# A recommendation tower: the transposed embeddings x0t made by TensorE and ScalarE instead of by eight DMAs and VectorE

**Profiler page.** The page is one execution under the profiler, slowest core; times in us unless marked ns, Lnnn a source line. Parts: engine busy times, 40 slices in busy tenths (PEclk is TensorE's granted clock), DMA queues, the critical chain, the costliest instruction groups (busy, mean ns, idle before and its releaser), DMA issues.

```text
span 1320.1 us, 19472 instructions
## 1 busy us (share of the span) xinstructions
PE 1280.2 (97%) x5072; PEld 955.9 (72%) x5072; DVE 998.4 (76%) x2501; ACT 932.0 (71%) x3298; POOL 980.9 (74%) x871
## 2 busy tenths in 40 slices
PE   1899999999999999999999999999999999999998
PEld 0567777777787777777787777777778777777787
DVE  3678888888628888888835888888882788888880
ACT  1568777777637877877736777778772788777791
POOL 7668888888728888888854888888882688888570
PEclk9999999999999999999999999999999999999999
DMA  5622222222201222222202122222220222222100
GB/s 170 199 71 72 70 66 51 51 57 71 69 24 49 72 71 72 72 71 70 61 16 70 44 52 56 69 70 72 72 72 5 67 72 71 70 62 50 36 1 1
DMA packets 158510, 83.71 MB, mean 63 GB/s; under 512 B 121727, under 2 KB 126911, under 8 KB 158144
## 3 DMA queue, kind: packets, MB, share of 16 engines
q1 hardware_dynamic: 148160, 79.84, 21.4%
q0 software_dynamic: 10240, 2.64, 2.3%
HBM read 75.85 MB, written 3.94 MB: 60 GB/s over the span
## 4 chain that ended last, share of the span: by engine, by line
PE 94%; POOL 2%; SPq 2%; DMA 1%; issue 1%; ACT 0%; DVE 0%; POOLq 0%
PE y_ps L408 22%; PE y_ps L412 22%; PE y_ps L409 22%; PE x_ps L398 14%; PE gram_ps L421 5%; PE y_ps L429 5%; POOL rows L340 2%; PE y_ps L449 1%; PE y_ps L445 1%; PE y_ps L440 1%; DMA blocks<-x0t 1%; SPq L252 0%; PE y_ps L437 0%; PE y_ps L436 0%; SPq L271 0%
## 5 line engine op out<-in xcount | busy, mean ns | idle before, releaser
L535 ACT ACTIVATE sums<-y_ps,x0t 128x128 f32<-128x128 f32 x3072 | 863.9, 389 | 253.8 <-PE y_ps L412 248.0
L357 POOL TENSOR_TENSOR sums<-sums 128x512 f32<-128x512 f32 x512 | 662.5, 1294 | 245.9 <-ACT sums L535 229.9
L629 DVE SCALAR_TENSOR_TENSOR sums<-y_ps,x0t,sums 128x128 f32<-128x128 f32 x2048 | 572.8, 344 | 257.6 <-PE y_ps L412 255.7
L408 PE MATMUL y_ps<-k_hi,x_hi 128*128 128x512 f32 x1280 | 612.2, 478 | 0.8 <-ACT x_hi L518 0.8
L412 PE MATMUL y_ps<-k_hi,x_lo 128*128 128x512 f32 x1280 | 506.1, 395 | 0.0
L409 PE MATMUL y_ps<-k_lo,x_hi 128*128 128x512 f32 x1280 | 505.6, 395 | 0.0
L340 POOL DMA_INDIRECT rows<-in_tables,idx x320 | 311.4, 973 | 58.6 <-issue 48.6
L408 PEld LDWEIGHTS y_ps<-k_hi,x_hi 128*128 128x128 f32 x1280 | 241.2, 188 | 105.3 <-issue 52.5
L409 PEld LDWEIGHTS y_ps<-k_lo,x_hi 128*128 128x128 f32 x1280 | 242.1, 189 | 100.1 <-issue 51.2
L412 PEld LDWEIGHTS y_ps<-k_hi,x_lo 128*128 128x128 f32 x1280 | 241.1, 188 | 57.4 <-DVE x_lo L614 0.4
L398 PE MATMUL x_ps<-pairs,w 120*128 120x512 f32 x448 | 232.0, 600 | 32.3 <-DVE pairs L600 32.3
(11 more groups left out here) (35 smaller groups left out, 187.7 us busy)
## 6 DMA issues: line engine op xcount, KB each, us to landing
pairs<-x_rows SPq DMA_DIRECT2D x224, 240.0 KB
xa<-x_rows SPq DMA_DIRECT2D x32, 240.0 KB
rows<-in_tables,idx POOLq DMA_INDIRECT x320
blocks<-x0t SPq DMA_DIRECT2D x256, 10.0 KB
x_rows<-rows SPq DMA_DIRECT2D x192, 20.0 KB, 1.7
gram<-in_k_t SPq DMA_DIRECT2D x1, 2560.0 KB, 11.6
k_sb<-in_k_t SPq DMA_DIRECT2D x1, 2560.0 KB
xq<-x_rows SPq DMA_DIRECT2D x128, 16.0 KB
```

The costliest lines, as they stand in the source:

```text
L357: nc.gpsimd.tensor_tensor(sums[:, j % 2, 1], sums[:, j % 2, 1], sums[:, j % 2, place(s)], ALU.add).then_inc(terms_added, 1)
L408: nc.tensor.matmul(ps[:, :], x1_hi[:, g % 2, n], k1_hi[:, k], start=True, stop=False)
L535: ins = nc.scalar.activation(weighted[:, o], y[:, o], ACT.Copy, scale=x0t[:, g % 2, j, m:m + 1])
L629: ins = nc.vector.scalar_tensor_tensor(acc[:, o], y[:, o], x0t[:, g % 2, j, m:m + 1], acc[:, o], ALU.mult, ALU.add)
```

**Timings so far.**

- time, median of 3 runs: 1321.67 us (1319.44 to 1321.89)
- the profiled execution: 1321.89 us, span 1320.1 us
- granted TensorE clock, mean: 0.997
- TensorE busy (matmul): 1280.2 us, 97%
- TensorE weight loads: 955.9 us, 72%
- VectorE busy: 998.4 us, 76%
- ScalarE busy: 932.0 us, 71%
- GpSimd busy: 980.9 us, 74%
- chain that ended last: TensorE 94%, GpSimd 2%, SyncE's queue 2%, DMA 1%

**Computes.**

```python
e = stack([tbl_m[ids[:, m]] for m in range(40)], axis=1)      # 1024 x 40 x 16, float32
x = e
for k in (k0, k1, k2):                                        # k0: 128x40x40; k1, k2: 128x128x40
    x = einsum('bhd,bmd,ohm->bod', x, e, k)
    outputs.append(sum(x, axis=-1))
z = concatenate(outputs, axis=1)                              # 1024 x 384
h = maximum(concatenate([z, dense_ctx], axis=1) @ W_top1 + b_top1, 0)
h = maximum(h @ W_top2 + b_top2, 0)
y = h @ W_top3
```

**Modification.**

`xq`, its eight DMAs a group and VectorE's transpose are gone. TensorE transposes the four 128-column slices of `xa` (120 partitions) against an identity of 120x120 into the bank `x1_ps`, after slot 3 of the group before; ScalarE copies every third column of the result (40 of 120) to `x0t`, which is now 40 wide. The identity is loaded at the start by three small DMAs into a zeroed tile. The first product of the first layer, which writes the same bank, waits for that copy.

```diff
--- before.py
+++ after.py
@@ -88,7 +88,7 @@
 
 SUM_AT = 4
 GRAM_AT = 4
-X0T_SLOT = 27
+X0T_SLOT = 3
 LOOKUPS = [2, 4, 4]
 
 
@@ -154,19 +154,17 @@
         b1_sb, b2_sb = sb("b1_sb", [128, H1 // 128]), sb("b2_sb", [128, H2 // 128])
         dense_sb = sb("dense_sb", [128, QB])
         mask = sb("mask", [128, TB])
+        ident = sb("ident", [PR, PR])
 
         starts = sb("starts", [128, LM], i32)
         ids_sb, idx = sb("ids_sb", [128, 2, LM], i32), sb("idx", [128, 2, LM], i32)
         rows = sb("rows", [128, 2, LM, D])
 
         xa = sb("xa", [PR, GN])
-
-
-        xq = sb("xq", [128, 2, NT, 32])
         pairs = sb("pairs", [PR, NP, GN])
 
         x1_hi, x1_lo = sb("x1_hi", [O, 2, GN], f32r), sb("x1_lo", [O, 2, GN], f32r)
-        x0t = sb("x0t", [128, 2, NT, 64])
+        x0t = sb("x0t", [128, 2, NT, M])
         sums = sb("sums", [128, 2, NSUM + NA, MC * O])
         x2 = sb("x2", [128, 2, O])
         blocks = sb("blocks", [128, 2, NT, TB, M1])
@@ -193,7 +191,7 @@
         ids_loaded = [sem(f"ids_loaded{e}") for e in range(2)]
         gathered = [sem(f"gathered{e}") for e in range(2)]
         rows_stored = [sem(f"rows_stored{e}") for e in range(2)]
-        xa_loaded, xq_loaded, zeroed = sem("xa_loaded"), sem("xq_loaded"), sem("zeroed")
+        xa_loaded, zeroed = sem("xa_loaded"), sem("zeroed")
         rot_loaded = [sem(f"rot_loaded{c}") for c in range(NP)]
         blocks_loaded = [sem(f"blocks_loaded{e}") for e in range(2)]
         dense_loaded, out_stored = sem("dense_loaded"), sem("out_stored")
@@ -207,6 +205,7 @@
         pairs_ready = sem("pairs_ready")
         x1_made = sem("x1_made")
         x1_hi_ready, x1_lo_ready, z0_ready = sem("x1_hi_ready"), sem("x1_lo_ready"), sem("z0_ready")
+        x0t_made = sem("x0t_made")
         x0t_ready = sem("x0t_ready")
 
         made = sem("made")
@@ -251,16 +250,6 @@
                                       runtime_checks=r.runtime_checks)
                     sp.dma_start(pairs[:, c, :], windows).then_inc(rot_loaded[c], 16)
 
-            def load_xq(g):
-                if g > 0:
-                    sp.wait_ge(x0t_ready, g)
-                at = slice(g * GB, (g + 1) * GB)
-                for half, (first, fields) in enumerate(((0, 32), (32, M - 32))):
-                    r = x0_rows[first:first + fields, at, :].rearrange("m b d -> m (b d)"
-                                                                       ).rearrange("m (j q i) -> q m j i", q=4, i=32)
-                    for q in range(4):
-                        sp.dma_start(xq[32 * q:32 * q + fields, half], r[q]).then_inc(xq_loaded, 16)
-
             def load_blocks(g):
 
                 sp.wait_ge(x0t_ready, g + 1)
@@ -268,7 +257,7 @@
                     sp.wait_ge(gram_made, (g - 1) * NT)
                 for b in range(TB):
                     n = slice(b * D, (b + 1) * D)
-                    sp.dma_start(blocks[n, g % 2, :, b, 0:M], x0t[n, g % 2, :, 0:M]).then_inc(blocks_loaded[g % 2], 16)
+                    sp.dma_start(blocks[n, g % 2, :, b, 0:M], x0t[n, g % 2]).then_inc(blocks_loaded[g % 2], 16)
 
             def store_rows(g):
                 sp.wait_ge(gathered[g % 2], dmas(g, LM))
@@ -287,13 +276,14 @@
             sp.dma_start(k1_raw, k1_t).then_inc(k1_loaded, 16)
             sp.dma_start(mask[:, :], block_mask).then_inc(small_loaded, 16)
             sp.wait_ge(zeroed, 3)
+            for r in range(RC):
+                at = slice(r * M, (r + 1) * M)
+                sp.dma_start(ident[at, at], identity).then_inc(small_loaded, 16)
             store_rows(0)
             load_x0(0)
-            load_xq(0)
             load_ids(2)
             store_rows(1)
             load_x0(1)
-            load_xq(1)
             sp.dma_start(k2_sb[:, :, :], k2_t).then_inc(late_loaded, 16)
             sp.dma_start(w1_sb[:, :, :], w1_z).then_inc(late_loaded, 16)
             sp.dma_start(w1d_sb[0:F_DENSE, :], w1_dense).then_inc(late_loaded, 16)
@@ -312,7 +302,6 @@
                 if g + 2 < NG:
                     store_rows(g + 2)
                     load_x0(g + 2)
-                    load_xq(g + 2)
                 if g + 1 < NG:
                     load_blocks(g + 1)
                 if g > 0 and g % QG == 0:
@@ -372,7 +361,7 @@
 
             nc.gpsimd.memset(blocks[:, :, :, :, :].rearrange("n e j b m -> n (e j b m)"), 0.0
                              ).then_inc(blocks_zeroed, 1)
-            pool.wait_ge(small_loaded, 16)
+            pool.wait_ge(small_loaded, (1 + RC) * 16)
             pool.wait_ge(blocks_zeroed, 1)
             for e in range(2):
                 nc.gpsimd.tensor_copy(blocks[:, e, :, :, M:M1],
@@ -392,12 +381,22 @@
                     wait_taken(pe, MADE[PLACE[what] - YB])
 
             def first_layer(g, c):
-                if c == 0 and g > 0:
-                    pe.wait_ge(z0_ready, g)
+                if c == 0:
+                    pe.wait_ge(x0t_ready, g + 1)
                 pe.wait_ge(pairs_ready, g * NP + c + 1)
                 ins = nc.tensor.matmul(x1_ps[:, :], w0[:, c, :], pairs[:, c, :], start=c == 0, stop=c == NP - 1)
                 if c == NP - 1:
                     ins.then_inc(x1_made, 1)
+
+            def transpose_x0(g):
+
+                if g > 0:
+                    pe.wait_ge(z0_ready, g)
+                pe.wait_ge(xa_loaded, (g + 1) * 16)
+                for j in range(NT):
+                    ins = nc.tensor.transpose(x1_ps[:, j * PR:(j + 1) * PR], xa[:, j * 128:(j + 1) * 128],
+                                              ident[:, :])
+                ins.then_inc(x0t_made, 1)
 
             def second_layer(g, s):
                 j, c = divmod(s, NC)
@@ -468,6 +467,8 @@
                             gram_of_tile(g, j - 2)
                         elif g > 0:
                             gram_of_tile(g - 1, j + 2)
+                    if g + 1 < NG and s == X0T_SLOT:
+                        transpose_x0(g + 1)
                     if g + 1 < NG and s in P_SLOTS:
                         first_layer(g + 1, P_SLOTS.index(s))
                     for kind, q, o in top_after(g, s):
@@ -487,6 +488,8 @@
                         if kind == "out":
                             make_out(q)
 
+            pe.wait_ge(small_loaded, (1 + RC) * 16)
+            transpose_x0(0)
             pe.wait_ge(w0_ready, 1)
             for c in range(NP):
                 first_layer(0, c)
@@ -523,6 +526,15 @@
                     act.wait_ge(pairs_ready, g * NP)
                 nc.scalar.activation(xa_ps[0:PR, :], xa[:, :], ACT.Copy).then_inc(xa_kept, 1)
 
+            def keep_x0t(g):
+
+                act.wait_ge(x0t_made, g + 1)
+                if g > 1:
+                    wait_taken(act, ("y", g - 2, VEC[-1]))
+                    act.wait_ge(blocks_loaded[g % 2], dmas(g - 2, TB))
+                transposed = x1_ps[:, 0:NT * PR].rearrange("n (j m r) -> n j m r", j=NT, r=RC)
+                nc.scalar.activation(x0t[:, g % 2], transposed[:, :, :, 0], ACT.Copy).then_inc(x0t_ready, 1)
+
             def weight_chunk(g, s):
                 j, c = divmod(s, NC)
                 y = bank_of(("y", g, s))
@@ -565,6 +577,8 @@
                         weight_chunk(g, s)
                     if g + 1 < NG and s == XA_SLOT:
                         keep_xa(g + 1)
+                    if g + 1 < NG and s == X0T_SLOT:
+                        keep_x0t(g + 1)
                     if c == GRAM_AT + 1:
                         if j > 1:
                             keep_gram(g, j - 2)
@@ -578,6 +592,7 @@
             act.wait_ge(k1_loaded, 16)
             nc.scalar.activation(k1_hi[:, :], k1_raw, ACT.Copy).then_inc(k1_hi_ready, 1)
             keep_xa(0)
+            keep_x0t(0)
             round_x1(0)
             for g in range(NG):
                 group(g)
@@ -599,16 +614,6 @@
                 dve.wait_ge(rot_loaded[c], g * 16 + 16)
                 nc.vector.tensor_tensor(pairs[:, c, :], pairs[:, c, :], xa_ps[0:PR, :], ALU.mult).then_inc(pairs_ready, 1)
 
-            def transpose_x0(g):
-
-                dve.wait_ge(xq_loaded, (g + 1) * 8 * 16)
-                if g > 1:
-                    wait_taken(dve, ("y", g - 2, VEC[-1]))
-                    wait_taken(dve, ("y", g - 2, SCA[-1]))
-                    dve.wait_ge(blocks_loaded[g % 2], dmas(g - 2, TB))
-                nc.vector.transpose(x0t[:, g % 2].rearrange("n j (h i) -> n h j i", i=32), xq[:, :, :, :]
-                                    ).then_inc(x0t_ready, 1)
-
             def low_x1(g):
                 dve.wait_ge(x1_hi_ready, g + 1)
                 nc.vector.tensor_tensor(x1_lo[:, g % 2], x1_ps[:, :], x1_hi[:, g % 2].bitcast(f32), ALU.subtract
@@ -650,14 +655,12 @@
                         sum_tile(g - 1, NT - 1)
                     if g + 1 < NG and s in PAIR_SLOTS:
                         pair_products(g + 1, PAIR_SLOTS.index(s))
-                    if g + 1 < NG and s == X0T_SLOT:
-                        transpose_x0(g + 1)
```

(3 more changed lines are left out.)

**Outcome.** New time over old: 1.0096, so slower.

The changed kernel takes 1334.09 us (median; 1332.07 to 1335.34) against 1321.2 us before: a ratio of 1.0096, 95% interval 1.0082 to 1.011, 0.96% slower. The profiled execution has a span of 1333.0 us, 12.9 us more than the one before.

The account below looks back on a forecast made before the run. TensorE was taken to bound the kernel nearly everywhere. 1321.7 us, plus 25 us for transposes, minus 3.3 us at the start, gave about 1343 us; range 1329 to 1366 us.

Parts of the forecast that it names:

- TensorE bounds the kernel and is paid in full: Mid-kernel: TensorE busy all 40 us of a 40 us stretch, so work moved onto it is paid in full once a group.
- taking the transpose from VectorE buys nothing: Each group: the removed VectorE transpose, about 0.44 us, lies off the path, so removing it saves nothing.
- 0.11 to 0.19 us an instruction: TensorE's transposes: 0.45 to 0.76 us a group with one instruction per transpose, 0.9 to 1.5 us with two.
- the 188 ns that a weight load lasts: TensorE's transposes: a fresh 128x128 weight load hides behind 512-column products but not fully behind 120 columns.
- about 0.10 us: TensorE's transposes: time for 120 columns at the plain f32 product's rate, taken to be less than the weight load.
- The term of 25 us: TensorE's four added transposes a group: likeliest 0.8 us, times 31 groups behind the start, +25 us.
- the lower end of the term: Low end for TensorE's added transposes over 31 groups: 14 us, with 47 us as the high end.
- the wait of 3.3 us for the first blocks transfer: At the start, 69.12 us: TensorE's wait should vanish without SyncE's xq issues ahead of the blocks transfers, -3.3 us.
- The ScalarE copy costs nothing: ScalarE, each group: one short copy of 160 elements fits its slack and is done before slot 7, adding no wait.

**Why the kernel became slower, and where the prediction was right or wrong.**

**Main cause: the transposes are TensorE work on an engine that never waits.** Before the change TensorE was busy 40.00 of 40.00 us in mid-kernel, and it is after. The four transposes a group cost 0.43 us of its time: the unchanged kernel with only these transposes added, their result unread, needs 321.62 us for eight groups instead of 318.17 us and 1332.1 us in all instead of 1321.76 us. With one transpose a group instead of four (`x0t` then lacks three of its four tiles) the changed kernel took 1325.5 us instead of 1334.09 us. 31 sets behind the start are 13.4 us. That TensorE bounds the kernel and is paid in full, and that taking the transpose from VectorE buys nothing, was predicted and held.

**The size of that term was wrong.** The prediction put a set at 0.8 us, 25 us in all, from an assumed 0.11 to 0.19 us an instruction and one or two instructions a transpose. It took the 188 ns that a weight load lasts as something that 120 streamed columns can't hide. Each transpose is one instruction, its weight load lasts 139 ns, and the loads overlap each other and the products: the transposes follow each other every 0.103 us. That is 0.86 ns a column, the rate of the plain f32 product, 0.216 us for 256 columns or 0.84 ns a column, which the prediction had worked out as "about 0.10 us" and then set aside for the longer load. 4 x 0.103 us was the right term. The term of 25 us was 11.6 us too high; 2.9 us that the prediction did not have, told below, worked the other way, so that the total of 1343 us was only 9 us over the measured 1334.09 us. That lay inside the range of 1329 to 1366 us; the 13.4 us lie just under the 14 us that it had as the lower end of the term.

The Trainium skill, on the page "TensorE: Matmul & The Clock Gate", Part 4: PE-mode transpose, gives about 390 ns for a 128x128 bf16 transpose in isolation and about 275 ns in one kernel's context; the trace's 266 ns from start to end, for f32 and 120 columns, is near the second. Taken as the cost of one, either the 275 or the 266 ns would give an estimate of 1.1 us a set, against 0.43 us measured; what counts when instructions queue is the distance of their starts. The Trainium skill, same page, section Terms, calls transpose mode 4 times faster for FP32. Here the gain over the plain f32 product is a factor of 2: one instruction instead of two, at the same time per column.

**The start: the predicted size, by luck.** The prediction let the wait of 3.3 us for the first blocks transfer vanish, as eight xq transfers no longer stand ahead of it. The wait did not vanish: it lasted 3.5 us. SyncE did begin to issue the blocks 5.8 us earlier, but its issues then took 8.79 instead of 5.98 us, and TensorE came 2.9 us earlier to the first Gram product (62.93 instead of 65.85 us): the rows of the second group were stored from 35.36 us on instead of 37.34 us, and the granted clock was 1.00 instead of 0.93 from 38 to 62 us. The Gram product started 2.7 us earlier all the same.

The start as a whole is 3.4 us shorter, but removing the transfers is not most of it. With them put back, unread, the changed kernel took 1335.34 us, only 1.25 us more, and still 2.7 us under what the transposes and the moved tiles should add (1321.76 + 13.4 + 2.9 us). The unchanged kernel with only the transposes added, and all its transfers, also came out 3 us under its sum (1332.1 us against 1321.76 + 13.4 us). Between two kernels with the old addresses and the same transposes the transfers made 2.5 us. Of what comes with the transposes, 0.43 us is known: one of the 31 sets falls into the wait for the blocks, which TensorE's work does not end. The rest stays open. In its trace the kernel with the transposes alone waits 1.2 us there instead of 3.3 us, and the clock behind the wait is 1.00 instead of 0.88; but the unchanged kernel at new addresses shows the same (1.17 us, 1.00) without a transpose, in an execution of 1322.02 us where its median was 1324.76 us. A single trace can't tell at the start what a change does from what one execution does.

**What the prediction did not have: about 3 us from the addresses of tiles.** Taking `xq` out, putting the identity in and narrowing `x0t` moved most tiles in SBUF. The fp32r products of 512 columns, three in every slot, then follow each other every 233.9 ns instead of 232.8 ns. The unchanged kernel with its tiles moved to the new addresses took 1324.76 us instead of 1321.59 us (ratio 1.0027, interval 1.0016 to 1.0038), with 0.65 us more in each eight groups, and the changed kernel with the old addresses took 1329.57 us instead of 1334.09 us, with 0.75 us less in each eight groups. That is 2.5 to 2.9 us over 31 groups.

**The ScalarE copy costs nothing,** as predicted: eight groups take 321.62 us with the copy and without it, at the same addresses. It lasts 0.38 us in a group of 40 us, in which ScalarE has 9 us of slack.

In sum, from the distances in the chain: 31 x 0.431 = 13.4 us for the transposes, 31 x 0.093 = 2.9 us for the addresses, and 3.4 us less at the start, which is what is left to the 12.9 us between the two profiled spans. These 3.4 us are a remainder; their parts are known only as far as said above.

**What to carry to other kernels.**

Where one engine is busy all the time, price a change by what it adds to that engine, and what it takes from the others at nothing. Take the price of a queued instruction from the distance between starts (here 0.103 us), not from how long it or its weight load lasts (266 and 139 ns): the row with the lengths gives no cost where lengths overlap. When a change adds, drops or resizes tiles, a control that does the old work at the new addresses tells the work from the placement.

**What the runs showed that was not expected.**

The distance between two fp32r products of 512 columns hangs on where tiles lie in SBUF. It even differs from slot to slot. From a slot's second product to its third, slots 11 and 16 stand at 229 to 230 ns in the three kernels with the addresses of before and in the one with only `pairs`, `x1_hi`, `x1_lo` and `x0t` moved back; in the four with new addresses they stand at 232 to 234 ns. In that one kernel, which ran once, the mean is 232.7 ns again. The Trainium skill, on the page "SBUF — State Buffer", section Who interferes with whom, says that TensorE never waits for another engine's access to SBUF; these runs don't show what the products wait for, only that 0.4 to 0.5% of their time goes with the placement (0.9 to 1.1 of 232.8 ns).

A wait of 3.3 to 3.5 us ahead of the first Gram product can cost more than itself. About its end the granted clock goes down for a moment. The stretch of 62 to 76 us in the changed kernel; then two stretches and the first products behind the wait in the changed kernel with the old addresses, where the wait was 1.2 us:

```profile
62.00:76.00 14.00, 10.48 (x35) 6.92 (x35) 5.67 (x14) 6.03 (x22) 7.35 (x6) 0.88 0.23 42
```

```profile
38.00:62.00 24.00, 21.84 (x82) 15.97 (x81) 15.37 (x42) 15.49 (x57) 16.04 (x15) 0.93 0.80 256
62.00:76.00 14.00, 12.85 (x50) 9.16 (x49) 9.12 (x27) 9.12 (x33) 7.94 (x8) 1.00 0.29 71
```

```profile
65.20 0.82 PE L421 MATMUL gram_ps<-blocks,x 128*128 128x328 f32 x2 [1.16 <-DMA blocks<-x0t]
65.85 1.02 PE L388 MATMUL x_ps<-pairs,w 120*128 120x512 f32 x2
```

A mean of 0.88 against 1.00 (the column after GpSimd's) is a part of the stretch at 1.2 instead of 2.4 GHz; the Gram product's two instructions end 1.46 us after their start instead of 0.82 us, and in the changed kernel the pair product behind it took 1.89 us instead of 1.02 us. In the second kernel the dip lies in the stretch before, 38 to 62 us (0.93), ahead of a wait for the blocks; what it costs there would shorten that wait, which is argued and not shown.
